# Idle TensorE products in fp32 instead of bf16, and a weight fold of eight products instead of sixteen

## The chip, the cores and the metric

The program runs on all 8 cores of one Trainium2 chip, the same code on each, each core on its own 4 of the 32 samples. The metric is the device time in microseconds of the slowest core. Nothing passes between the cores.

## The reference

Two layers, one after the other, on x of 32 samples x 64 rows x 256 columns, in fp32.

Layer 0 is a cross attention with 8 heads and 64 channels over 256 positions:

```
xn  = groupnorm(input) * gamma + beta
q   = Wq xn + bq                      k, v = split(Wkv context + bkv)
att = softmax((q s)(k s))             y = att v        (8 heads, 256 x 256 scores)
x   = input + Wo y + bo
```

Layer 1 is a recurrent layer (time mixing, then channel mixing):

```
xa  = layernorm(x); sx = shift(xa) - xa; five mixes of xa and sx through small products
w, r, k, v, g = products of the mixes with square weights
s   = a + w s, out = r (faaaa a + s)  (64 steps, 32 heads of 8)
x   = x + (groupnorm(out) * g) Wo
xc  = layernorm(x); key and receptance mixes; x = x + sigmoid(..) * (relu(..)^2 Wv)
```

## The kernel before

Each core holds its 4 samples wholly in SBUF. Every engine has its own program, written out by hand in order, and the engines are tied by semaphores; layer 0 (function `attention`) is followed on each engine by layer 1 (function `rwkv`).

**The opening.** SyncE issues, in this order, the loads of X (L375), of the context (two halves, L377) and of the last part of layer 0's parameters (L380: wv, wo, bv, bo and the identity, 322.5 KB). Then it waits for those loads, and only then issues shift, state and layer 1's 3.4 MB of parameters (L383 to L385). ScalarE issues the first two parts of layer 0's parameters (L567). Meanwhile VectorE writes zeros to the tile `idle` (L420), and TensorE runs ten *idle products* on it: `keep_clock` (L144 to L147) multiplies the zero tile by itself into a PSUM bank that nobody reads. The argument is how many products; each has 128 x 128 weights and 512 columns, all bf16. TensorE waits for `idle_set` before the first.

**The group norm and the folds.** Once X is there, VectorE makes the moments (L425, L428), TensorE averages them over the channels (L648), two idle products follow, then VectorE makes the spread (L432 to L436), TensorE averages that (L652), and two more idle products follow. Then comes the first weight fold (L658, Wq with Wk, 16 products of 64 x 64 weights and 64 columns), the fold of the bias (L663), two idle products, and the first projections (`product("qq", ...)`, L683), which need the normalised X of VectorE (L446) and the copy of the fold by ScalarE (L577).

**The second weight fold.** After the scores of unit 0 (L713) TensorE waits for the last part of the parameters and folds Wv with Wo (L770 to L774). It makes, for each of 4 pairs of heads v and each head h of the pair, the same 64 x 64 product twice, once into the upper and once into the lower 64 partitions of the bank `z_fold[h]`, since both halves are needed later. Four such products lie on four different 64 x 64 quarters of the array. Then come the scores of unit 1, a small product for the output's bias (L780), the first z product (L693), and the rest of `qq`. ScalarE copies the fold out (L620), before the exponentials of unit 0 (L588), and VectorE takes the maxima of unit 0 (L456) meanwhile. GpSimd copies the identity (L389) from the last part of the parameters.

**The loop of the attention.** 16 units follow; in each TensorE makes scores (L713), turns the probabilities (L737) and attends (L757), ScalarE makes the exponentials (L588), GpSimd scales them (L400), and VectorE and ScalarE share the copies.

**Layer 1.** TensorE has idle products in three places: nine after the first mix products (L1416), ahead of the turn of the normalised second half of the rows (`N1.turn`, L195); eight after the output products (L1454); and seven between the two turns of the second norm (L1456), each ahead of a turn that waits for VectorE's normalise (L187).

An fp32 product is two instructions on TensorE for one in the source (so the 16 products of a fold stand as x32 in the profile); a bf16 product is one.

Of the kernel before, what the change touches and what calls it, by code (L numbers as in the profile page):

```python
# [14 lines left out]
BF16 = mybir.dt.bfloat16  # L15
# [5 lines left out]
P = 128  # L21
PAIRS = B // 2
CC = 64
HP = 4
# [15 lines left out]


FIELDS0 = [("block", P), ("gamma", 1), ("beta", 1), ("wq", HP * CC), ("wk", HP * CC), ("bq", 2 * HP),
           ("wv", HP * CC), ("wo", HP * CC), ("bv", HP), ("bo", 1), ("ident", P)]
FIELDS = [*[(n, CT) for n in VECTORS],
          ("maa_w1", CT * MAA * MD), ("maa_w2", C), ("maa_w2g", C), ("decay_w1", CT * DD), ("decay_w2", C),
          *[(n, CT * C) for n in SQUARES],
# [16 lines left out]
def build(nc, dram):  # L63

    with ExitStack() as es:
# [5 lines left out]

        shared = Shared(nc, es, sb, sem)
        first = attention(nc, sb, sem, shared, dram)
        second = rwkv(nc, sb, sem, shared, dram)
        with nc.Block() as program:
# [35 lines left out]
class Shared:  # L111


    def __init__(self, nc, es, sb, sem):
        self.psum = es.enter_context(nc.psum_tensor("psum", [P, 8 * 512], FP32))
        self.banks = [self.psum[:, b * 512:(b + 1) * 512] for b in range(8)]
        self.params = sb("params_sb", [P, WIDTH])
        self.X = sb("X", [P, PAIRS, C])
        self.ident = sb("ident", [P, P])
        self.eps = sb("eps", [P, 1])  # L120
        self.idle = sb("idle", [P, 512], BF16)
        self.shift = sb("shift_sb", [P, 2, CT, B])
        self.state = sb("state_sb", [P, CT, HS, B])
        self.norm1 = Norm(sb, sem, "time")
        self.norm2 = Norm(sb, sem, "channel")
        self.gn_half = sb("gn_half", [P, 2, CT])
        self.a = sb("a", [P, CT * HS, B, L])
        self.xx = sb("xx", [P, CT, T])
        self.state_sum = sb("state_sum", [P, CT, B])
        self.constants_ready = sem("constants_ready")  # L130
        self.state_centred = sem("state_centred")
        self.decay_zeroed = sem("decay_zeroed")
        self.low_input = sem("low_input")
        self.low_product = sem("low_product")
# [6 lines left out]
        v = self.params[:, at:at + width]  # L141
        return v.rearrange("p (a b) -> p a b", a=dims[0]) if dims else v

    def keep_clock(self, nc, bank, n):  # L144

        for _ in range(n):
            nc.tensor.matmul(bank[:, :], self.idle[:, 0:P], self.idle[:, :], start=True, stop=True)  # L147


class Norm:  # L150
# [103 lines left out]
def attention(nc, sb, sem, shared, dram):  # L254

    banks, X, ident, norm1 = shared.banks, shared.X, shared.ident, shared.norm1
    p0 = sb("params0_sb", [P, WIDTH0])

    def par0(name, *dims):
        at, width = OFF0[name]  # L260
        t = p0[:, at:at + width]
        return t.rearrange("p (a b) -> p a b", a=dims[0]) if dims else t

    wq, wk, wv, wo = (par0(n, HP, CC) for n in ("wq", "wk", "wv", "wo"))
    bq, bv, block = par0("bq", HP, 2), par0("bv"), par0("block")
    SCALE = CC ** -0.5
    HALF = [slice(0, CC), slice(CC, P)]
    HALF_PAIRS = [(h, copy) for h in range(2) for copy in range(2)]
# [24 lines left out]
    turned = banks[4:6]  # L293
# [6 lines left out]
    z_fold = [b[:, 0:HP * CC].rearrange("p (v c) -> p v c", v=HP) for b in (spare, banks[6])]  # L300
# [24 lines left out]
    idle_set = sem("idle_set")  # L325
# [91 lines left out]
                    .then_inc(shared.constants_ready, 1)  # L417

    def vector(dve):
        nc.vector.memset(shared.idle[:, :], 0.0).then_inc(idle_set, 1)  # L420
        nc.vector.memset(shared.eps[:, :], EPS).then_inc(eps_set, 1)

        dve.wait_ge(loaded_x, 16)
# [88 lines left out]
        for g in range(UNITS):  # L512
            m, v = divmod(g, HP)
# [35 lines left out]
        n = 2 * QT - 1  # L549
# [91 lines left out]

    def tensor(pe):
        pe.wait_ge(idle_set, 1)
        shared.keep_clock(nc, turned[1], 10)

        pe.wait_ge(loaded0[0], 16)
        pe.wait_ge(stats_done, 2 * PAIRS)
        nc.tensor.matmul(block_mean, block, moments[:, :, 0], start=True, stop=True).then_inc(gn_means, 1)  # L648
        shared.keep_clock(nc, turned[1], 2)

        pe.wait_ge(gn_offsets, 3)
        nc.tensor.matmul(block_var, block, spread[:, :], start=True, stop=True).then_inc(gn_vars, 1)  # L652
        shared.keep_clock(nc, turned[1], 2)

        pe.wait_ge(loaded0[1], 16)
        for v in range(HP):
            for h, copy in HALF_PAIRS:
                ins = nc.tensor.matmul(qk_fold[h][HALF[copy], v, :], wq[HALF[h], v, :], wk[HALF[h], v, :],  # L658
                                       start=True, stop=True)
        ins.then_inc(qk_folded, 1)  # L660
        for v in range(HP):
            for rows in HALF:
                ins = nc.tensor.matmul(bias_fold[rows, v, :], wk[:, v, :], bq[:, v, :], start=True, stop=True)  # L663
        ins.then_inc(bias_folded, 1)
        shared.keep_clock(nc, turned[1], 2)

        def wait_taken(kind, n):

# [99 lines left out]

        wait_taken("qq", 2)
        for v in range(HP):  # L770
            for h, copy in HALF_PAIRS:
                ins = nc.tensor.matmul(z_fold[h][HALF[copy], v, :], wv[HALF[h], v, :], wo[HALF[h], v, :],
                                       start=True, stop=True)
        ins.then_inc(z_folded, 1)  # L774
        score(1)
# [2 lines left out]
        for v in range(HP):  # L778
            for rows in HALF:
                ins = nc.tensor.matmul(bias_out[rows], wo[:, v, :], bv[:, v:v + 1], start=v == 0, stop=v == HP - 1,  # L780
                                       skip_group_check=True)
# [5 lines left out]
        for g in range(UNITS):  # L787
            m, v = divmod(g, HP)
# [17 lines left out]
        attend(UNITS - 1)  # L806

    return Layer(sync, gpsimd, vector, scalar, tensor)


# [6 lines left out]
def rwkv(nc, sb, sem, shared, dram):  # L817
# [6 lines left out]
    par, banks, X, ident = shared.par, shared.banks, shared.X, shared.ident  # L824
# [40 lines left out]
    bank = [bank[:, 0:T] for bank in banks]  # L865
# [411 lines left out]
    def tensor(pe):  # L1277
# [135 lines left out]

        mix(0)
        pe.wait_ge(shared.decay_zeroed, CT)
        shared.keep_clock(nc, banks[5], 9)  # L1416
        N1.turn(nc, pe, turn1, ident, [1])
        project_low_decay(0)
        low_products(nc, pe, shared, 1, low_banks_of(shared, 1))
# [30 lines left out]
        for b in range(TT):  # L1450
            pe.wait_ge(S["gated"], b + 2)
            nc.tensor.matmul(output_bank[b], yd[:, 1, TOKENS[b]], W["Wo"][:, 1, :], start=False, stop=True)\
                .then_inc(S["output_product"], 1)
        shared.keep_clock(nc, banks[4], 8)  # L1454
        N2.turn(nc, pe, turn2[0], ident, [0])
        shared.keep_clock(nc, banks[4], 7)  # L1456
        N2.turn(nc, pe, turn2[1], ident, [1])

        def key(b):
# [26 lines left out]
        for piece in VALUES:  # L1486
            value(*piece)

    return Layer(sync, gpsimd, vector, scalar, tensor)


# [23 lines left out]
def constants0():  # L1515

    p = np.arange(P)
    block = (p[:, None] // CC == p[None, :] // CC).astype(np.float32) / np.float32(CC)
    return {"block": block, "ident": np.eye(P, dtype=np.float32)}


def tiles(a):

    return a.reshape(-1, P, a.shape[1]).transpose(1, 0, 2).reshape(P, -1)


def pack0(inputs):

    def l0(name):
        return np.asarray(inputs["L0_xattn_" + name])  # L1530

    def twice(a):
        return np.concatenate([a, a], 0)

    def by_head(w):

        pairs = w.reshape(HP, 2, CC, -1)
        full = np.zeros((HP, 2, CC, 2, w.shape[1]), w.dtype)
        for h in range(2):
            full[:, h, :, h] = pairs[:, h]  # L1540
        return tiles(full.reshape(HP * P, -1))

    f = {"wq": tiles(l0("Wq")), "wk": tiles(l0("Wkv")[:HP * P]), "wv": tiles(l0("Wkv")[HP * P:]),
         "bq": by_head(l0("bq")[:, None]), "wo": tiles(np.ascontiguousarray(l0("Wo").T)),
         "bv": l0("bkv")[HP * P:].reshape(HP, P).T,
         "gamma": twice(l0("gamma")[:, None]), "beta": twice(l0("beta")[:, None]), "bo": twice(l0("bo")[:, None]),
         **constants0()}
    return np.ascontiguousarray(np.concatenate([f[name] for name, _ in FIELDS0], 1))
# [50 lines left out]
```

## Time and profile before

| | |
|---|---|
| median of 3 runs | 116.34 us (116.19 to 119.48) |
| the profiled execution's own time | 116.79 us |
| span of its slowest core (core 7), first to last instruction | 114.8 us |
| spans of the other cores | 114.2 to 114.7 us |
| granted TensorE clock, mean of each core | 0.997 to 1.000 |
| busy: TensorE products, VectorE, ScalarE, GpSimd | 103.8, 87.4, 69.4, 45.7 us |

The profile is of the slowest core. A row of a timeline gives the start, the duration, the engine, the line and the operation; PE is a TensorE product, PEld a weight load of TensorE, which can lie beside a product. The ends of products are modelled.

### The profile page before, as it was taken

How to read it: one execution, taken by the hardware profiler on the slowest of the kernel's cores; microseconds unless marked ns; L12 is line 12 of the kernel's file. 1: busy time of each engine (PE TensorE's matmuls, PEld its weight loads, DVE VectorE, ACT ScalarE, POOL GpSimd, SP SyncE). 2: the span in 40 equal slices, each digit the busy share in tenths (PEclk: the TensorE clock that was granted, in tenths of full speed). 3: DMA queues.
4: the chain of work that ended last, by engine and by line, in shares of the span. 5: the costliest groups of instructions: out<-in, count | busy, mean ns of one | idle time of the engine just before them, and what ended most of it. 6: DMA issues, size and time to landing. Idle time of an engine off the chain costs nothing.

```text
span 114.8 us, 2647 instructions; the slowest of 8 cores (114.2 to 114.8 us)
## 1 busy us (share of the span) xinstructions
PE 103.8 (90%) x934; PEld 67.1 (58%) x934; DVE 87.4 (76%) x216; ACT 69.4 (60%) x214; POOL 45.7 (40%) x93
## 2 busy tenths in 40 slices
PE   5999997999999999999887997989999699699990
PEld 2257755666646665666545654766785465344980
DVE  0337685878787789898686689999979999598852
ACT  3016698889988998899797956152152106823830
POOL 0001066283556656388558000023949995000000
PEclk9999999999999999999999999999999999999999
DMA  2991999800000000000000000000000000000002
GB/s 58 238 185 38 230 352 319 314 12 6 0 3 6 0 0 3 6 0 0 9 0 0 0 6 0 0 0 3 0 0 0 0 6 0 0 0 0 0 0 91
DMA packets 1980, 5.40 MB, mean 47 GB/s; under 512 B 432, under 2 KB 1584, under 8 KB 1840
## 3 DMA queue, kind: packets, MB, share of 16 engines
q1 hardware_dynamic: 1680, 4.91, 15.4%
q10 hardware_dynamic: 288, 0.33, 1.1%
q8 instruction: 7, 0.11, 0.4%
q14 instruction: 5, 0.04, 0.1%
HBM read 4.98 MB, written 0.26 MB: 46 GB/s over the span
## 4 chain that ended last, share of the span: by engine, by line
PE 65%; DVE 17%; ACT 8%; issue 4%; DMA 3%; DVEq 0%; ACTq 0%
PE psum L713 13%; PE psum L757 12%; PE psum L737 8%; PE psum L147 5%; PE psum L1380 4%; PE psum L693 3%; DMA X<-x_dram 3%; DVE xj L1002 3%; ACT probs L588 3%; PE psum L683 3%; PE psum L1280 3%; DVE s L1074 3%; PE psum L1465 2%; DVE xj L994 2%; DVE a L1065 2%
## 5 line engine op out<-in xcount | busy, mean ns | idle before, releaser
L400 POOL TENSOR_SCALAR probs<-probs,recip 128x256 f32<-128x256 f32 x63 | 29.2, 482 | 23.6 <-DVE recip L462 23.5
L588 ACT ACTIVATE probs<-psum,neg_max 128x256 f32<-128x256 f32 x64 | 29.9, 482 | 0.0
L456 DVE TENSOR_REDUCE neg_max<-psum 128x4 f32<-128x1024 f32 x16 | 19.5, 1218 | 2.4 <-PE psum L713 2.4
L713 PE MATMUL psum<-cd,qq 64*128 64x256 f32 x128 | 17.9, 395 | 0.7 <-ACT probs L588 0.6
L757 PE MATMUL psum<-pT,z 128*64 128x256 f32 x128 | 17.2, 391 | 1.3 <-DVE pT L486 1.3
L757 PEld LDWEIGHTS psum<-pT,z 128*64 128x64 f32 x128 | 8.2, 136 | 9.3 <-issue 4.8
L588 ACT ACTIVATION_READ_ACCUMULATOR probs<-psum,neg_max 128x1 f32 x64 | 13.6, 212 | 0.0
L737 PEld LDWEIGHTS psum<-ident,probs 64*128 64x128 f32 x256 | 9.5, 138 | 6.6 <-issue 6.1
L147 PE MATMUL psum<-idle 128*128 128x512 bf16 x40 | 12.0, 445 | 1.2 <-DVE idle L420 1.2
L713 PEld LDWEIGHTS psum<-cd,qq 64*128 64x128 f32 x128 | 12.0, 186 | 1.8 <-issue 0.7
L486 DVE COPY pT<-psum 128x512 f32<-128x512 f32 x16 | 10.9, 682 | 2.2 <-PE psum L737 2.1
L737 PE MATMUL psum<-ident,probs 64*128 64x64 f32 x256 | 11.5, 228 | 0.8 <-DVE xa_time L473 0.5
L975 POOL TENSOR_TENSOR rs<-r,s 128x256 f32<-128x256 f32 x15 | 10.8, 734 | 2.9 <-ACT r L1196 2.0
L613 ACT COPY pT<-psum 128x512 f32<-128x512 f32 x16 | 9.4, 589 | 4.1 <-PE psum L737 4.0
L1074 DVE TENSOR_TENSOR_SCAN s<-psum,a 128x256 f32<-128x256 f32 x16 | 10.8, 686 | 0.4
L1380 PE MATMUL psum<-v,params_sb 128*128 128x256 f32 x32 | 9.8, 399 | 0.4 <-DVE a L1065 0.3
L147 PEld LDWEIGHTS psum<-idle 128*128 128x128 bf16 x40 | 4.2, 116 | 5.8 <-issue 2.2
L1380 PEld LDWEIGHTS psum<-v,params_sb 128*128 128x128 f32 x32 | 5.5, 189 | 3.1 <-DVE a L1065 1.6
L469 DVE TENSOR_SCALAR qq<-psum,qq_bias 128x256 f32<-128x256 f32 x8 | 3.7, 480 | 3.9 <-PE psum L683 3.9
L1280 PE MATMUL psum<-xj,params_sb 128*128 128x256 f32 x24 | 6.3, 383 | 0.0
L947 POOL TENSOR_TENSOR xj<-xj,xa_time 128x256 f32<-128x256 f32 x1 | 0.7, 682 | 13.5 <-DVE xj L1002 13.5
L1065 DVE TENSOR_TENSOR a<-psum,k 128x252 f32<-128x252 f32 x12 | 4.9, 407 | 1.1 <-PE psum L1380 1.0
(144 smaller groups left out, 150.8 us busy)
## 6 DMA issues: line engine op xcount, KB each, us to landing
params_sb<-params_dram SPq DMA_DIRECT2D x1, 3408.0 KB, 14.3
cd<-ctx_dram SPq DMA_DIRECT2D x2, 256.0 KB, 6.6
params_sb<-params_dram SPq DMA_DIRECT2D x1, 322.5 KB, 7.0
params_sb<-params_dram ACTq DMA_DIRECT2D x1, 260.0 KB, 5.3
X<-x_dram SPq DMA_DIRECT2D x1, 256.0 KB, 3.9
out_dram<-X SPq DMA_DIRECT2D x2, 128.0 KB, 1.7
params_sb<-params_dram ACTq DMA_DIRECT2D x1, 65.0 KB, 3.6
state_sb<-state_dram SPq DMA_DIRECT2D x1, 32.0 KB, 3.3
```

The costliest lines, as they stand in the source:

```text
L147: nc.tensor.matmul(bank[:, :], self.idle[:, 0:P], self.idle[:, :], start=True, stop=True)
L400: nc.gpsimd.tensor_scalar(row, row, recip[:, s, n:n + 1], 1.0, ALU.mult, ALU.mult)\
L456: nc.vector.tensor_reduce(neg_max[:, g % 2, :], both_scores(g), mybir.AxisListType.X, ALU.max, negate=True)\
L486: nc.vector.tensor_copy(row_half(g, 1), blocks(turned[1])).then_inc(pT_by_dve, 1)
L588: nc.scalar.activation(probs[:, g % PROBS, h, q, :], scores(g, h)[:, q * C:(q + 1) * C], ACT.Exp, bias=neg_max[:, s, n:n + 1], accum_out=s ...
L713: ins = nc.tensor.matmul(scores(g, h)[:, q * C:(q + 1) * C], qq[HALF[h], m, v, q * P:(q + 1) * P], cd[HALF[h], m, :], start=True, stop=True)
L737: ins = nc.tensor.transpose(blocks(turned[r])[:, (h * QT + k) * QT + q, :], probs[rows, g % PROBS, h, q, k * P:(k + 1) * P], ident[rows, r ...
L757: ins = nc.tensor.matmul(acc[m % 2][HALF[h]], z[:, m, k, 2 * v + h, :], pT[:, g % 2, h, k, :], start=v == 0 and k == 0, stop=v == HP - 1 a ...
L975: nc.gpsimd.tensor_tensor(rs[:, n % RING, :], r[:, c, :], s[:, n % RING, :], ALU.mult)\
L1074: nc.vector.tensor_tensor_scan(s[:, n % RING, :], factors.rearrange("p b l -> p (b l)"), a[:, n, :, :].rearrange("p b l -> p (b l)"), 0.0, ...
L1280: ins = nc.tensor.matmul(bank, w[:, ci, cols], src[:, ci, :], start=ci == 0, stop=ci == CT - 1)
L1380: nc.tensor.matmul(spread_bank(n), spread[:, t, :], v1[:, c, :], start=True, stop=True)\
```

## The change

The zero tile becomes fp32 (2 KB in a partition, not 1) and is written in two halves, each with a count of `idle_set`. `keep_clock` takes a list of column counts, one product each, and the calls are rewritten with fewer products. In layer 0's parameters, wv holds each block of 64 columns twice side by side, so that one product with 128 weight columns writes both halves of the bank; the second fold has 8 products where it had 16. The first fold (L658) stays as it was.

```
-           ("wv", HP * CC), ("wo", HP * CC), ("bv", HP), ("bo", 1), ("ident", P)]
+           ("wv", HP * 2 * CC), ("wo", HP * CC), ("bv", HP), ("bo", 1), ("ident", P)]
...
-        self.idle = sb("idle", [P, 512], BF16)
+        self.idle = sb("idle", [P, 512])
...
-    def keep_clock(self, nc, bank, n):
-
-        for _ in range(n):
-            nc.tensor.matmul(bank[:, :], self.idle[:, 0:P], self.idle[:, :], start=True, stop=True)
+    def keep_clock(self, nc, bank, *columns):
+
+        for n in columns:
+            nc.tensor.matmul(bank[:, 0:n], self.idle[:, 0:P], self.idle[:, 0:n], start=True, stop=True)
...
-        nc.vector.memset(shared.idle[:, :], 0.0).then_inc(idle_set, 1)
+        nc.vector.memset(shared.idle[:, 0:256], 0.0).then_inc(idle_set, 1)
+        nc.vector.memset(shared.idle[:, 256:512], 0.0).then_inc(idle_set, 1)
...
-        shared.keep_clock(nc, turned[1], 10)
+        shared.keep_clock(nc, turned[1], 256)
+        pe.wait_ge(idle_set, 2)
+        shared.keep_clock(nc, turned[1], 512, 512)
...
-        shared.keep_clock(nc, turned[1], 2)
+        shared.keep_clock(nc, turned[1], 256)
...
         for v in range(HP):
-            for h, copy in HALF_PAIRS:
-                ins = nc.tensor.matmul(z_fold[h][HALF[copy], v, :], wv[HALF[h], v, :], wo[HALF[h], v, :],
+            for h in range(2):
+                ins = nc.tensor.matmul(z_fold[h][:, v, :], wv_twice[HALF[h], v, :], wo[HALF[h], v, :],
                                        start=True, stop=True)
...
-        shared.keep_clock(nc, banks[5], 9)
+        shared.keep_clock(nc, banks[5], 512, 512, 128)
...
-        shared.keep_clock(nc, banks[4], 8)
+        shared.keep_clock(nc, banks[4], 512, 512)
         N2.turn(nc, pe, turn2[0], ident, [0])
-        shared.keep_clock(nc, banks[4], 7)
+        shared.keep_clock(nc, banks[4], 512, 384)
```

The call with 2 becomes one with 256 in three places (after L648, after L652, after L663). On the host, wv is packed with each block of 64 columns repeated. The views of wq, wk, wv and wo keep their layout otherwise.

## Rows read from the trace of the kernel before

**Rows 1.** The page: its head, and the granted clock and DMA rate in 40 slices

```profile
span 114.8 us, 2647 instructions; the slowest of 8 cores (114.2 to 114.8 us)
...
PEclk9999999999999999999999999999999999999999
...
GB/s 58 238 185 38 230 352 319 314 12 6 0 3 6 0 0 3 6 0 0 9 0 0 0 6 0 0 0 3 0 0 0 0 6 0 0 0 0 0 0 91
```

**Rows 2.** The chain that ended last, in order of time: start us, us, what

```profile
7.46 0.45 PE psum L147 x2
...
9.10 0.54 PE psum L147 x2
9.63 1.50 PE psum L683 x12
...
12.04 0.62 PE psum L772 x32
...
15.39 0.59 ACT z L606
```

**Rows 3.** Single lines of the kernel: durations in ns, shortest/median/longest, and first and last start

```profile
L147 PEld LDWEIGHTS psum<-idle x40: 95/98/292, 1.2 to 105.5; 128*128 128x128 bf16 x40
L147 PE MATMUL psum<-idle x40: 376/379/634, 1.2 to 105.7; 128*128 128x512 bf16 x40
...
L652 PEld LDWEIGHTS psum<-spread_sq,params_sb x2: 186/188/189, 7.1 to 7.2; 128*128 128x128 f32 x2
...
L772 PEld LDWEIGHTS psum<-params_sb x32: 129/134/135, 12.0 to 12.4; 64*64 64x64 f32 x32
...
L1380 PE MATMUL psum<-v,params_sb x32: 379/379/483, 76.8 to 94.7; 128*128 128x256 f32 x32
```

**Rows 4.** Timeline, four mix products side by side on the array: 32 x 128 weights

```profile
66.51 0.54 PEld L1295 LDWEIGHTS psum<-low,params_sb 32*128 32x128 f32 x16 [0.39 <-issue]
66.51 0.73 PE L1295 MATMUL psum<-low,params_sb 32*128 32x128 f32 x16
```

**Rows 5.** Timeline around the second fold

```profile
9.70 0.29 POOL L389 COPY ident<-params_sb 128x128 f32<-128x128 f32 x1 [9.25 <-DMA params_sb<-params_dram]
...
11.96 0.56 PEld L772 LDWEIGHTS psum<-params_sb 64*64 64x64 f32 x32 [0.33 <-issue]
11.97 0.69 PE L772 MATMUL psum<-params_sb 64*64 64x64 f32 x32
12.08 1.23 DVE L456 TENSOR_REDUCE neg_max<-psum 128x4 f32<-128x1024 f32 x1 [0.42 <-PE psum L713]
...
12.73 0.65 ACT L620 COPY wz<-psum 128x256 f32<-128x256 f32 x2 [1.07 <-PE psum L772]
13.34 0.48 ACT L588 ACTIVATE probs<-psum,neg_max 128x256 f32<-128x256 f32 x1
```

**Rows 6.** Timeline of the opening, core 7

```profile
1.19 4.45 PE L147 MATMUL psum<-idle 128*128 128x512 bf16 x10 [1.19 <-DVE idle L420]
...
5.80 0.56 PE L648 MATMUL psum<-moments,params_sb 128*128 128x2 f32 x2 [0.16 <-DVE moments L428]
...
6.22 0.68 PE L147 MATMUL psum<-idle 128*128 128x512 bf16 x2
```

**Rows 7.** Timeline of the opening, core 2: a core whose product pace rises later

```profile
5.72 1.01 PE L147 MATMUL psum<-idle 128*128 128x512 bf16 x2
...
7.51 0.40 PE L658 MATMUL psum<-params_sb 64*64 64x64 f32 x12
```

**Rows 8.** Timeline, idle products of layer 1 and the turns behind them

```profile
67.17 2.12 PE L147 MATMUL psum<-idle 128*128 128x512 bf16 x9
...
69.30 0.20 PEld L195 LDWEIGHTS psum<-ident,xh_time 128*128 128x128 f32 x2 [0.51 <-DVE xh_time L187]
...
102.38 1.89 PE L147 MATMUL psum<-idle 128*128 128x512 bf16 x8
...
104.10 0.20 PEld L195 LDWEIGHTS psum<-ident,xh_channel 128*128 128x128 f32 x2 [0.33 <-DVE xh_channel L187]
```

**Rows 9.** DMA issues: size and time from issue to landing

```profile
params_sb<-params_dram SPq DMA_DIRECT2D x1, 322.5 KB, 7.0
```

More of the change, by code:

```diff
@@ L262, in par0 @@
         return t.rearrange("p (a b) -> p a b", a=dims[0]) if dims else t
-    wq, wk, wv, wo = (par0(n, HP, CC) for n in ("wq", "wk", "wv", "wo"))
+    wq, wk, wv_twice, wo = (par0(n, HP) for n in ("wq", "wk", "wv", "wo"))
     bq, bv, block = par0("bq", HP, 2), par0("bv"), par0("block")
@@ L648, in tensor @@
         nc.tensor.matmul(block_mean, block, moments[:, :, 0], start=True, stop=True).then_inc(gn_means, 1)
-        shared.keep_clock(nc, turned[1], 2)
+        shared.keep_clock(nc, turned[1], 256)
         pe.wait_ge(gn_offsets, 3)
         nc.tensor.matmul(block_var, block, spread[:, :], start=True, stop=True).then_inc(gn_vars, 1)
-        shared.keep_clock(nc, turned[1], 2)
+        shared.keep_clock(nc, turned[1], 256)
         pe.wait_ge(loaded0[1], 16)
@@ L664, in tensor @@
         ins.then_inc(bias_folded, 1)
-        shared.keep_clock(nc, turned[1], 2)
+        shared.keep_clock(nc, turned[1], 256)
         def wait_taken(kind, n):
@@ L1541, in by_head @@
         return tiles(full.reshape(HP * P, -1))
-    f = {"wq": tiles(l0("Wq")), "wk": tiles(l0("Wkv")[:HP * P]), "wv": tiles(l0("Wkv")[HP * P:]),
+    f = {"wq": tiles(l0("Wq")), "wk": tiles(l0("Wkv")[:HP * P]), "wv": np.repeat(tiles(l0("Wkv")[HP * P:]).reshape(P, HP, 1, CC), 2, 2).reshape(P, HP * 2 * CC),
          "bq": by_head(l0("bq")[:, None]), "wo": tiles(np.ascontiguousarray(l0("Wo").T)),
```

## Prediction

> **What bounds the kernel now.** I read four views in this order. First the head of the page and the slices of the clock and of the transfers [rows 1]: one core spans 114.8 us, the granted clock shows 9 in every slice, and the transfers are over after the first fifth. So this is no kernel of memory, and the question is what lies on TensorE. Second the chain of waits in order of time [rows 2]. In the opening it runs on TensorE almost without a break from 7 us to 15.39 us: two idle products (0.45 us) before the first fold, two more (0.54 us) before the projections, the projections, the second fold (0.62 us), and so on up to the z product that ScalarE takes at 15.39 us. These are three places that the change edits, and all three are links of the chain. Third the durations of single lines [rows 3], for what one weight load and one product cost in each form. Fourth timelines of the places where the change acts [rows 4 to 8].
>
> **Part 1: idle products, time on the array.** A bf16 product of 512 columns shows 379 ns, and each of the two instructions of an fp32 product with 256 columns also shows 379 ns [rows 3]. So 256 columns in fp32 are worth two bf16 products of 512. By that the new calls are exact copies of the old time: 1280 columns for the ten (5 x 2), 256 for two in three places, 1152 for the nine, 1024 for the eight, 896 for the seven. Counted in instructions it is 26 in place of 40, but the array streams as long as before. Gain from streaming: 0.
>
> **Part 2: the first weight load of each idle call.** An fp32 load of 128 x 128 shows 188 ns and the bf16 one 98 ns [rows 3], so 0.09 us more. Inside a run of idle products the load lies under the product before it, 379 ns long, and costs nothing. It shows where nothing long runs before it: after the products with 2 columns of L652 and of L663. Both places are on the chain [rows 2], with TensorE itself late: the first fold and the projections start when the idle products are done. 2 x 0.09 = +0.18 us. Bounds: 0, if the load finds cover after all, to 0.36 us, if the second load of each pair shows too.
>
> The Trainium skill, page "TensorE: Matmul & The Clock Gate", section "Weight-path perf modes — Fast Weight Load (FWL) and DoubleRow", has a rule that speaks against this edit: the fast load of weights is on for 128 weight columns when the type is not fp32. The idle tile loses it by turning fp32. The trace agrees: 98 against 188 ns. Were the rule not to hold here, this part would be 0 and the forecast 116.8 us.
>
> **Part 3: the start.** The ten products take 4.45 us from 1.19 us, 0.44 us each, twice what they take later (1.89 us for eight, most of it 0.22 each [rows 8]): that is the 1.2 GHz level, although the clock's line reads 9 there, and the later one is 2.4 GHz. The first weight load there is longer too; allow 0.2 us. The run then ends at 5.64 + 0.2 = 5.84 us against the 5.80 us at which the average of the moments starts, which waits for VectorE [rows 6]; as the recorded end contains a tail of a modelled product, I take 0, with bounds 0 to +0.2 us. The second memset lies under the first idle product (two instructions of 0.44 us from 1.19 us; the first half is the same number of bytes as the old tile). Core 2, whose pace rises later, needs 1.01 us for the pair after L648 and starts the fold at 7.51 us [rows 7]; there the longer load counts at the slow level, some +0.2 us, but that core's span was 0.4 us shorter than core 7's, so it doesn't set the time. In core 7 the pair at 6.22 us takes 0.68 us and ends ahead of 7.07; it has room for 0.09 us.
>
> **Part 4: the idle products in layer 1.** They end close to the moment when VectorE's normalise releases the turn: the nine end at 69.29 us as recorded and the turn's load starts at 69.30 us, held by VectorE's normalise; for the eight the turn's load starts at 104.10 us, again held by VectorE [rows 8]. The new calls stream as long, their first load lies behind a product of 128 or 256 columns or costs 0.09 us in the first of the three places, where the tail is cover. I take 0 for all three, bounds -0.05 to +0.2 us.
>
> **Part 5: the second fold.** Before, 32 instructions in rounds of four, each on its own quarter of the array. The 32 loads cover 0.56 us; taking the last load's 0.134 us away leaves 0.43 us for 7 steps, 0.061 us a round [rows 3, 5]. After, there are 16 instructions in rounds of two, so again 8 rounds, but each load has 128 columns, not 64. 64 columns more cost 188 - 134 = 54 ns, so a load streams 54 ns for 64 columns and about 107 ns for 128. The nearest row of loads with 128 columns side by side is L1295: 16 loads in rounds of four cover 0.54 us, (0.54 - 0.187) / 3 = 0.118 us a round, with products no shorter than here [rows 4]. So the loads of the new fold cover 7 x 0.118 + 0.187 = 1.01 us, +0.45 us; with 0.107 us a round they cover 0.94 us, +0.38 us. I take +0.42 us. Halving the products saves nothing, as the rounds and not the instructions set the pace. Bounds: below, the pace of instructions holds (0.56 / 32 = 0.0175 us each), 16 of them 0.28 us, so -0.28 us; above, no load lies under a product, 0.107 + 0.054 = 0.161 us a round, 7 x 0.161 + 0.187 = 1.31 us, +0.75 us.
>
> Is there cover? TensorE goes on with the scores of unit 1 and then a small product that waits for ScalarE's copy of the fold. ScalarE copies the fold from 12.73 us for 0.65 us and starts the exponentials at 13.34 us, while their maxima are ready at 12.08 + 1.23 = 13.31 us [rows 5]. So ScalarE has 0.03 us of room and TensorE none: the chain goes from the fold through the z product to ScalarE's copy at 15.39 us [rows 2]. The 0.42 us pass on, and as the loop behind is a chain of TensorE too, I let them pass to the end.
>
> **Part 6: 128 KB more to load.** The last part of the parameters is 322.5 KB and took 7.0 us to land, 9.70 us being the time when GpSimd goes on [rows 5, 9]. With the 185 to 238 GB/s of the slices of that time [rows 1] 128 KB are 0.6 us more: 10.3 us, against a fold at 11.96 us. Hidden with 1.6 us to spare. If it landed in proportion (7.0 x 128 / 322.5 = 2.8 us later, 12.5 us), the fold would wait 0.5 us: the upper bound. It is the last load in its queue, so X and the context don't wait for it. SyncE issues shift, state and the large parameters 0.6 us later; they are used half a kernel later.
>
> **The sum.** +0.18 + 0 + 0 + 0.42 + 0 = +0.60 us. The profiled execution took 116.79 us with a span of 114.8 us, so it would take 117.39 us with 115.4 us. It was 0.45 us above the median of the runs, 116.34 us; on the median the sum gives 116.94, and I predict 116.9 us.
>
> **The rivals.**
> - *Instructions set the pace of the fold.* Then it gains 0.28 us, against 0.18 us of loads: 116.24 us, not slower. For it: the loads of a round follow each other closely, four in 0.06 us. Against it: L1295 has four instructions in a round too and takes 0.118 us for it. The point is whether a round of two loads with 128 columns takes under 0.06 us. Chance 0.10.
> - *Loads don't lie under products in the fold.* +0.75 + 0.18 = +0.93 us: 117.27 us. The Trainium skill, same page, section "The mechanism" on packing small matmuls, says that a load overlaps with products only when its row group differs, which in the fold would leave the two of one row group in series; that would give this number. The trace leans against it, 0.118 us a round at L1295, where a load and a product of 128 columns in series would need twice 0.107. Chance 0.13.
> - *The delay is absorbed behind the fold.* Then only the loads of part 2 remain, or less: 116.5 us. For it, ScalarE has idle time near the z product; against it, the chain. Chance 0.12.
> - *The clock.* Zeros in fp32 might be less activity to the chip than bf16, or the reverse. If the rise came only after the projections begin at 9.63 us, the TensorE work of the chain from 7.07 us on would take twice as long: about 2.5 us more, with the sum above 119.4 us. The point is a pair of idle products still at 1 us behind L652. Against it: most of this kernel is fp32 products at the full level [rows 1]. Chance 0.05. The same loss would follow if the level fell in the last idle stretch.
>
> **How the numbers follow.** The forecast has 0.60, the rivals 0.10, 0.13, 0.12 and 0.05. The range runs from the first rival's 116.2 to 117.8 us, the third part's and the fold's upper bounds together (0.75 + 0.36 + 0.2 = 1.3 us, and some for the spread of the runs). About 2% (114.0 and 118.7 us) is what a measurement of this kernel tells from no change: nothing but the clock passes it upwards, nothing that I found downwards. So faster 0.02, same 0.93, slower 0.05.
>
> **What would show it right or wrong.** The second fold's loads cover about 1.0 us, not 0.56. The scores of unit 1 start 0.6 us later than now, and so does ScalarE's z copy. The idle call before the first fold and that before the projections each take 0.09 us more. The three idle stretches of layer 1 stand at their old lengths, with VectorE releasing the turns. The identity's copy starts at 10.3 us and nothing waits for it. A fold of 0.3 us, or a span that is not longer while the fold is, would make me wrong.

## The result, and the profile after

| | before | changed |
|---|---|---|
| median of 15 runs each | 116.54 us | 116.94 us |
| ratio, 95% interval | | 1.0031 [1.0018, 1.0044] |
| the same in us (times 116.54) | | +0.36 [0.21, 0.51] |
| TensorE products and weight loads in the profile | 934 and 934 | 904 and 904 |

The changed kernel is a little slower: below the 2% that a few runs tell, but clear of zero with 15 runs on each side. The forecast was 116.9 us. Its sum, though, was +0.60 us on a median of 116.34 us, and the measured difference is +0.36 us. That 116.94 us lies so close to 116.9 us is luck: the kernel before came out at 116.54 us with more runs, and this made up for a term that was too large. The ratios here and below leave out executions that took over 1.5% more than the fastest of their kernel; the medians hold all of them.

In the profiled execution of the changed kernel cores 0 and 4 took 119.6 and 119.8 us because TensorE kept the pace of its 1.2 GHz level until 17 us there. The kernel before has such cores too, so I read cores in which the level rose early: core 7 of the changed kernel beside core 4 of the kernel before.

The spans of the changed kernel's cores (span and mean granted clock):

```profile
core 0: 119.6 us, clock 1.000
...
core 4: 119.8 us, clock 1.000
...
core 7: 114.4 us, clock 1.000
```

The opening of the kernel before, core 4, timeline of TensorE's weight loads (where a view's window ends inside a group, the group's count and duration are those up to there):

```profile
7.11 0.56 PEld L658 LDWEIGHTS psum<-params_sb 64*64 64x64 f32 x32 [0.42 <-DMA params_sb<-params_dram]
7.74 0.55 PEld L663 LDWEIGHTS psum<-params_sb 128*64 128x64 f32 x16
8.30 0.11 PEld L147 LDWEIGHTS psum<-idle 128*128 128x128 bf16 x2
8.84 1.16 PEld L683 LDWEIGHTS psum<-xn,wqk 64*128 64x128 f32 x12 [0.42 <-DVE xn L446]
10.18 0.73 PEld L713 LDWEIGHTS psum<-cd,qq 64*128 64x128 f32 x8 [0.17 <-ACT qq L597]
11.24 0.56 PEld L772 LDWEIGHTS psum<-params_sb 64*64 64x64 f32 x32 [0.33 <-issue]
11.87 0.73 PEld L713 LDWEIGHTS psum<-cd,qq 64*128 64x128 f32 x8
...
13.49 0.30 PEld L693 LDWEIGHTS psum<-wz,cd 64*128 64x128 f32 x4
```

The same stretch of the changed kernel, core 7 (L661 is the first fold, L686 the projections, L716 the scores, L775 the second fold, L696 the z product):

```profile
7.36 0.56 PEld L661 LDWEIGHTS psum<-params_sb 64*64 64x64 f32 x32 [0.33 <-issue]
7.99 0.55 PEld L666 LDWEIGHTS psum<-params_sb 128*64 128x64 f32 x16
8.55 0.30 PEld L147 LDWEIGHTS psum<-idle 128*128 128x128 f32 x2
9.18 1.16 PEld L686 LDWEIGHTS psum<-xn,wqk 64*128 64x128 f32 x12 [0.33 <-DVE xn L447]
10.52 0.73 PEld L716 LDWEIGHTS psum<-cd,qq 64*128 64x128 f32 x8 [0.17 <-ACT qq L598]
11.39 1.00 PEld L775 LDWEIGHTS psum<-params_sb 64*128 64x128 f32 x16
12.28 0.77 PEld L716 LDWEIGHTS psum<-cd,qq 64*128 64x128 f32 x8
...
13.94 0.30 PEld L696 LDWEIGHTS psum<-wz,cd 64*128 64x128 f32 x4
```

X comes in at a different time in each core: VectorE's first statistics start at 4.16 us in the one and at 4.32 us in the other. From there:

| from the statistics of X to | before, core 4 | changed, core 7 | difference |
|---|---|---|---|
| the projections' first load | 4.68 us | 4.86 us | +0.18 |
| the second fold's first load | 7.08 us | 7.07 us | -0.01 |
| the second scores' first load | 7.71 us | 7.96 us | +0.25 |
| the z product's first load | 9.33 us | 9.62 us | +0.29 |
| the last value product's load at the end of the kernel | 106.45 us | 106.76 us | +0.31 |

The reader sees three things. The 0.18 us of the two idle calls are there. They are then gone at the second fold, which I had not expected. And whatever stands at the z product stands, within 0.02 us, at the last product 97 us later. The opening is a chain, and the products behind it give nothing back. The comparison ends at that product because the last store differs from core to core: in the early cores of the kernel before the whole way from X to the end is 109.8 to 110.1 us.

The fold's loads cover 1.00 us, as forecast, and no load waits in front of them: the row of L775 has no bracket, where that of L772 has 0.33 us of idle time.

### The profile page after: what moved, and what is told of

Its sections match the earlier page's. It is cut to its first block, busy times and chain, and to the rows that moved or that the text cites. A ratio compares the mean times of both kernels' runs of the same rounds, so it can differ in the third digit from the quotient of the medians.

```text
span 119.8 us, 2588 instructions; the slowest of 8 cores (114.1 to 119.8 us)
## 1 busy us (share of the span) xinstructions
PE 109.0 (91%) x904; PEld 72.4 (60%) x904; DVE 87.9 (73%) x217; ACT 69.2 (58%) x214; POOL 46.0 (38%) x93
## 4 chain that ended last, share of the span: by engine, by line
PE 67%; DVE 16%; ACT 7%; DMA 4%; issue 3%; DVEq 0%; ACTq 0%
PE psum L716 13%; PE psum L760 12%; PE psum L740 8%; PE psum L147 7%; PE psum L686 4%; DMA X<-x_dram 4%; PE psum L1383 3%; PE psum L696 3%; DVE xj L1005 3%; ACT probs L589 3%; PE psum L1283 3%; DVE s L1077 3%; PE psum L1468 2%; DVE xj L997 2%; DVE a L1068 2%
## 5 line engine op out<-in xcount | busy, mean ns | idle before, releaser
L716 PE MATMUL psum<-cd,qq 64*128 64x256 f32 x128 | 18.7, 410 | 0.6 <-ACT probs L589 0.6
L147 PE MATMUL psum<-idle 128*128 128x512 f32 (+3 forms) x26 | 14.0, 672 | 1.2 <-DVE idle L420 1.2
L716 PEld LDWEIGHTS psum<-cd,qq 64*128 64x128 f32 x128 | 12.7, 195 | 1.8 <-issue 0.7
L1077 DVE TENSOR_TENSOR_SCAN s<-psum,a 128x256 f32<-128x256 f32 x16 | 10.8, 686 | 0.4
L147 PEld LDWEIGHTS psum<-idle 128*128 128x128 f32 x26 | 5.9, 253 | 4.5 <-issue 2.9
L686 PE MATMUL psum<-xn,wqk 64*128 64x256 f32 x32 | 6.4, 503 | 0.0
L598 ACT ACTIVATE qq<-psum,qq_bias 128x256 f32<-128x256 f32 x8 | 3.8, 475 | 3.6 <-PE psum L686 3.5
```

What stands on the lines that cost most here:

```text
L147: nc.tensor.matmul(bank[:, 0:n], self.idle[:, 0:P], self.idle[:, 0:n], start=True, stop=True)
L686: ins = nc.tensor.matmul(bank[s][:, 0:C], wqk[HALF[s], v, :, :], xn[HALF[s], p, :], start=True, stop=True)
L716: ins = nc.tensor.matmul(scores(g, h)[:, q * C:(q + 1) * C], qq[HALF[h], m, v, q * P:(q + 1) * P], cd[HALF[h], m, :], start=True, stop=True)
L1077: nc.vector.tensor_tensor_scan(s[:, n % RING, :], factors.rearrange("p b l -> p (b l)"), a[:, n, :, :].rearrange("p b l -> p (b l)"), 0.0, ...
```

## Experiments

Each run was timed in five rounds beside the kernel before and profiled. As tenths of a us are near the resolution of the times, the traces of cores whose clock rose early carry the verdicts. The numbers "X to ..." are differences of starts as in the table above; "the z product" and "the next scores" mean their first load.

**Theory.** What a step costs on TensorE depends on the tile shape of its neighbours, that is on how many rows and columns of the array each product takes. Where the shape changes, the next load waits until the last product has drained and then lies uncovered; where it stays, the load goes under the products before it. The wide fold has the shape of the scores on both sides (64 x 128 of the array), the old one (64 x 64) had not. **Rivals:** the fold's longer rounds pass on in full, as I had predicted; the idle products in fp32 or the 128 KB account for the difference.

**The fold alone.**

```diff
-            for h, copy in HALF_PAIRS:
-                ins = nc.tensor.matmul(z_fold[h][HALF[copy], v, :], wv[HALF[h], v, :], wo[HALF[h], v, :],
+            for h in range(2):
+                ins = nc.tensor.matmul(z_fold[h][:, v, :], wv_twice[HALF[h], v, :], wo[HALF[h], v, :],
```

> The kernel before with the second fold in 8 products and wv twice in the parameters; the idle products stay bf16. Theory (price of the tile's shape): the rounds of the fold take 0.39 us more, but scores, fold and scores now all use 64 x 128 tiles, so the fold's first load starts 0.19 us earlier behind the scores and the next scores' load 0.13 us earlier behind the fold. Net +0.11 us, so 1.0010 of before, and the path from X's statistics to the bias product of the output grows by 0.11 us. Rival (the fold's rounds pass on in full, as predicted): +0.42 us, 1.0036.

Ratio 0.9992 [0.9960, 1.0023], which holds +0.11 us and, at its upper edge, rules out +0.42 us. Core 0, timeline of the weight loads:

```profile
9.16 1.17 PEld L683 LDWEIGHTS psum<-xn,wqk 64*128 64x128 f32 x12 [0.42 <-DVE xn L446]
10.49 0.73 PEld L713 LDWEIGHTS psum<-cd,qq 64*128 64x128 f32 x8 [0.17 <-ACT qq L597]
11.37 1.00 PEld L772 LDWEIGHTS psum<-params_sb 64*128 64x128 f32 x16
12.26 0.77 PEld L713 LDWEIGHTS psum<-cd,qq 64*128 64x128 f32 x8
13.36 0.55 PEld L780 LDWEIGHTS psum<-params_sb 128*64 128x64 f32 x16 [0.33 <-ACT wz L620]
13.92 0.19 PEld L693 LDWEIGHTS psum<-wz,cd 64*128 64x128 f32 x2
```

Projections to fold is 2.21 us (2.40 before), fold to the next scores 0.89 us (0.63), fold to z product 2.55 us (2.25). So -0.19 and +0.30, net +0.11 us: the theory's number, and the rival's 0.42 us is out. Six of the eight cores show it; in cores 3 and 4 the scores of unit 0 start 0.17 and 0.10 us late, for a reason that the run with the bytes alone shows.

**The idle products alone** (all calls as in the changed kernel, fold and wv as before).

> All idle products as in the changed kernel (fp32, fewer), the second fold and wv as before. Theory (the first load of an fp32 idle call is uncovered behind products of 2 columns): from X's statistics to the first projection +0.18 us, layer 1 unchanged, in all +0.18 us, 1.0015. Rival A (fewer instructions help somewhere): not above 1.000. Rival B (fp32 zeros let the clock rise later): the start is longer than before by over 0.3 us on most cores.

Ratio 0.9997 [0.9975, 1.0018], too wide to tell 0.18 us from nothing. The trace tells it: core 4, whose statistics of X start at 4.28 us:

```profile
6.68 0.30 PEld L147 LDWEIGHTS psum<-idle 128*128 128x128 f32 x2
7.31 0.56 PEld L661 LDWEIGHTS psum<-params_sb 64*64 64x64 f32 x32 [0.33 <-issue]
7.94 0.55 PEld L666 LDWEIGHTS psum<-params_sb 128*64 128x64 f32 x16
8.50 0.30 PEld L147 LDWEIGHTS psum<-idle 128*128 128x128 f32 x2
9.13 0.95 PEld L686 LDWEIGHTS psum<-xn,wqk 64*128 64x128 f32 x10 [0.33 <-DVE xn L447]
```

X to the projections is 4.85 us against 4.68 us, and X to the last value product 106.63 us against 106.45 us: +0.18 us, all of it in the opening. The 0.30 us that the two loads of an idle call cover were 0.21 us before ahead of the first fold and 0.11 us ahead of the projections. Neither rival A nor B: in seven of the eight cores X to the fold is 7.25 to 7.46 us, where the kernel before has 7.08 to 7.52 us; the eighth, core 1, stayed at the low level longer, as happens in the kernel before.

**The bytes alone** (wv twice in the parameters, the fold in 16 products from the first copy).

> wv twice in the parameters (128 KB more to load), but the fold in 16 products reading the first copy only, idle products as before. Theory: the identity's copy on GpSimd starts about 0.6 to 1.3 us later and nothing waits for it, 1.000. Rival (the load costs): some +0.1 us or more, seen as TensorE waiting for the parameters before the second fold.

Ratio 1.0040 [1.0000, 1.0080]. Six of the eight cores have X to fold at 7.08 to 7.10 us as in the kernel before, and in a seventh the clock rose later. Core 3 takes 2.68 us from the projections to the fold instead of 2.40 us, and its first fold was 0.11 us late as well. Its scores of unit 0, its fold, and the loads of the context:

```profile
10.88 0.76 PEld L713 LDWEIGHTS psum<-cd,qq 64*128 64x128 f32 x8 [0.42 <-ACT qq L597]
11.97 0.56 PEld L772 LDWEIGHTS psum<-params_sb 64*64 64x64 f32 x32 [0.33 <-DMA params_sb<-params_dram]
...
L377 SPq DMA_DIRECT2D cd<-ctx_dram x2: 595/644/693, 1.2 to 2.0; - x2
...
DMA to landing us min/median/max: 7.5/8.1/8.8
```

The bracket of L772 names the DMA where the kernel before has "issue" [rows 5], but the fold lost nothing by that wait: the idle time is 0.33 us in both, and in both the load starts 0.30 us behind the start of the last product of the scores. The loss stands ahead of it. The scores start 1.59 us behind the projections instead of 1.34 us, as they wait for the context: its second half, issued at 2.0 us, landed 8.8 us later at 10.8 us, 0.1 us ahead of their load, where it lands at 9.3 us in core 4 of the kernel before. Cores 3 and 4 of the fold alone have the same wait, with the context at 10.6 and 10.1 us. In the four profiled executions with the 128 KB that are compared here (changed, fold alone, bytes alone, and both together below) the second half lands after 10 us in 11 of 32 cores; in four without (before, idle products alone, first fold wide, pair by halves) in 1 of 32. So what these bytes delay is the context, which was issued ahead of them; how they delay it no run shows.

The slowest core of this profile, core 1, lost its time elsewhere, in the last store: its last value product is on time and its end 1.6 us late. In 7 of the 12 executions core 1 or 3 is the slowest with 115.6 to 116.3 us, as core 1 is here, so the ratio comes mostly from such ends and not from the opening. The fold alone loads the same bytes and has one such execution of 12. Why, the record leaves open, and with it what the bytes cost on average.

**The first fold made wide too.** Its neighbours have other shapes. The lower half of the folded weights is made from the next head's columns, so that no more bytes are loaded; that part of the result is not the reference's.

```diff
-            for h, copy in HALF_PAIRS:
-                ins = nc.tensor.matmul(qk_fold[h][HALF[copy], v, :], wq[HALF[h], v, :], wk[HALF[h], v, :],
+            for h in range(2):
+                ins = nc.tensor.matmul(qk_fold[h][:, v, :], wq_flat[HALF[h], v * CC:v * CC + P], wk[HALF[h], v, :],
```

> The kernel before with the first fold (Wq with Wk) in 8 products of 128 weight columns; to leave the loads alone the second 64 columns are those of the next head, so the lower half of the folded weights is not what the reference needs. Its neighbours on TensorE have other tile shapes (idle products 128 x 128 before, bias fold 128 x 64 behind), so no change of shape is saved. Theory (rounds cost 0.39 us, and only equal neighbours give some back): from the fold's first load to the bias fold's first load +0.39 us, the whole +0.39 us, 1.0033. Rival (a wide fold costs 0.11 us wherever it stands, the drain behind it is shorter by itself): +0.1 to +0.25 us there.

Core 0, weight loads:

```profile
7.38 0.97 PEld L659 LDWEIGHTS psum<-params_sb 64*128 64x128 f32 x16 [0.42 <-DMA params_sb<-params_dram]
8.42 0.55 PEld L664 LDWEIGHTS psum<-params_sb 128*64 128x64 f32 x16
8.98 0.11 PEld L147 LDWEIGHTS psum<-idle 128*128 128x128 bf16 x2
```

Fold to bias fold is 1.04 us, against 7.74 - 7.11 = 0.63 us before: +0.41 us, and X to the projections is 5.09 us against 4.68 us, the same +0.41 us. The last value product comes 0.42 us later in the cores with an early clock. The same edit costs 0.41 us here and 0.11 us in the other place, so it is the neighbours.

The kernel before shows the same without any edit, wherever one line follows another. Three steps of its loop (core 4):

```profile
28.74 0.63 PEld L757 LDWEIGHTS psum<-pT,z 128*64 128x64 f32 x8 [0.33 <-issue]
29.75 0.57 PEld L737 LDWEIGHTS psum<-ident,probs 64*128 64x128 f32 x16 [0.38 <-issue]
30.34 0.76 PEld L713 LDWEIGHTS psum<-cd,qq 64*128 64x128 f32 x8
```

L757 (128 x 64) follows projections of 64 x 128. Where the shape changes there is idle time with no wait; where it stays (L737 to L713) there is none. Over all eight cores no product across a change of shape starts less than 0.304 us behind the start of an fp32 product with 256 columns (37 changes in a core, 28 of them at 0.304 to 0.315 us); without a change 27 of 34 starts are at most 0.22 us apart (core 7). That the time is a drain is my reading of this; that it hangs on the change of shape is what is shown. (Ratio of the run with the wide first fold: 1.0004 [0.9975, 1.0033]: the interval just reaches the number and tells nothing.)

**The other way round: give the idle products the neighbours' shape.** If a change of shape costs time, the idle pair ahead of the projections can save it.

```diff
-        shared.keep_clock(nc, turned[1], 2)
+        for _ in range(2):
+            for s, rows in enumerate(HALF):
+                nc.tensor.matmul(turned[s][:, :], shared.idle[rows, 0:P], shared.idle[rows, :], start=True, stop=True)
```

> The kernel before with the idle pair ahead of the projections made in two rounds of two 64 x 128 tiles (upper and lower 64 rows, bf16, 512 columns each), the shape of the projections' tiles; the time that it streams stays. Theory (a change of tile shape costs about 0.09 us of drain and the cover of the first load, 0.1 us): the projections' first load starts under the last idle product, X to the scores of unit 0 is 0.2 us shorter and the whole 0.2 us, 0.9984, with the clock as in the kernel before. Rival (the gap behind the idle products is not the shape's): nothing changes, 1.000.

116.32 us median beside 116.62 us, ratio 0.9976 [0.9964, 0.9988]: faster, clear of zero. Core 3 (statistics of X at 4.29 us):

```profile
8.43 0.11 PEld L667 LDWEIGHTS psum<-idle 64*128 64x128 bf16 x4
8.77 1.19 PEld L685 LDWEIGHTS psum<-xn,wqk 64*128 64x128 f32 x12 [0.23 <-DVE xn L446]
10.13 0.52 PEld L715 LDWEIGHTS psum<-cd,qq 64*128 64x128 f32 x6 [0.17 <-ACT qq L597]
```

The projections' load starts 0.34 us behind the idle loads, not 0.54 us (8.84 - 8.30 in the kernel before). X to the projections is 4.49 us, 0.19 us less, and X to the second fold 6.91 us, 0.17 us less. This version beats the kernel before; against the changed kernel it was not timed, but the two ratios put it ahead.

**Both together** (wide second fold, idle pair by halves).

> The second fold in 8 wide products with wv twice in the parameters, and the idle pair ahead of the projections by halves as in the run above. Theory: the two add, +0.11 - 0.2 us = -0.1 us, 0.9992; but the fold comes 0.4 us earlier against the longer load of the parameters, so in some cores it waits for them. Rival: as above, +0.11 us.

Ratio 0.9985 [0.9969, 1.0001]. Core 4: X to the projections 4.49 us, to the fold 6.72 us, to the z product 9.27 us (9.33 before), to the last value product 106.38 us (106.45). The two effects add to within 0.03 us. No core waited for the context or the parameters in this profile.

**What the idle pairs are worth.** Both pairs stand on the chain, so the obvious step is to drop them. This run and the three behind it share one comparison, in which the kernel before itself had a median of 119.53 us (fastest run 116.94 us), above the median of this run (118.97 us). So the ratios of these four say little by themselves, and I read clocks and traces.

```diff
-        shared.keep_clock(nc, turned[1], 2)
...
         ins.then_inc(bias_folded, 1)
-        shared.keep_clock(nc, turned[1], 2)
```

> The kernel before without the two idle products behind the variance product and without the two behind the bias fold; all else as before. Theory (both pairs stand on the path): the first projection starts when VectorE's first normalised half is ready, about 0.3 us earlier than before (0.5 us of idle work and switching goes at each place, the rest is then VectorE's), and this goes through to the end: -0.3 us, 0.9973. Rival (the pairs hold the clock): the granted clock rises later on several cores and the gain is lost or turns into a loss of 0.3 us and more.

The ratio is 1.0127 [1.0050, 1.0205]: the rival. Over the six executions 19 of 48 cores had a mean clock below 0.99, at least one in each; of the kernel before beside it 9 of 88 cores, none in six of eleven. The theory's number is there in the cores that kept their clock: in core 1 the projections start at 8.37 us with the statistics of X at 3.98 us, 4.39 us, 0.29 us less than before. But core 2 lost it (windows of its opening: busy time of PE, PEld, DVE, ACT and POOL, then the granted clock, the share of the DMA engines and GB/s):

```profile
5.90:9.20 3.30, 2.40 (x56) 1.74 (x56) 1.61 (x8) 1.13 (x4) 0.00 (x0) 1.00 0.98 229
9.20:12.70 3.50, 3.50 (x18) 2.87 (x20) 1.89 (x6) 1.42 (x3) 0.29 (x1) 0.51 0.05 14
12.70:16.00 3.30, 3.30 (x66) 2.25 (x62) 2.23 (x2) 2.05 (x9) 0.00 (x0) 1.00 1.08 242
```

From 9.2 to 12.7 us, behind a stretch with 2.40 us of products in 3.30 us, the clock is at 0.51, the 1.2 GHz level, and the twelve instructions of the projections took 2.83 us instead of 1.57 us; its span is 116.0 us. Core 0 is slower still with 116.7 us: there the pace was still the low one at the first fold, whose loads cover 0.95 us instead of 0.56 us. The slowest core sets the time, and one of eight is enough.

> The changed kernel without its idle product of 256 columns behind the variance product and the one behind the bias fold. Theory: the 0.18 us of uncovered loads go together with the products, so X to first projection is the same as in the run without the pairs above (about 0.5 us less than in the changed kernel), and only the fold's 0.11 us stay over it. Against the kernel before -0.2 us, 0.998. Rival (loads in fp32 cost elsewhere too): it stays over 0.2 us behind the run above.

The same loss, 1.0112 [1.0039, 1.0185], with four cores at a mean clock of 0.98 (cores 2, 3, 5 and 7). Where nothing fell before the projections, X to the projections is 4.39 us in core 7, as in the run above. So this part of the theory holds. The times can't tell whether loads in fp32 cost elsewhere, since the clock covers it, but the cores that kept their clock can: from the projections to the last value product's load cores 0 and 4 take 101.9 us, as core 0 of the fold alone does. They cost nothing elsewhere.

> The kernel before without the nine, eight and seven idle products of layer 1. Theory: the turns behind them wait for VectorE's normalise, so nothing is gained, 1.000, and the product stretches behind them are as long as before. Rival (they hold the clock): in some cores the products of the keys and values take longer, up to twice, +1 us or more.

Also the rival, and strongly: 1.0273 [1.0173, 1.0372]. Windows of core 2:

```profile
65.00:71.70 6.70, 3.78 (x42) 2.38 (x38) 6.00 (x21) 4.20 (x8) 0.00 (x0) 1.00 0.01 2
71.70:75.10 3.40, 3.40 (x26) 2.50 (x26) 2.19 (x8) 0.54 (x2) 0.00 (x0) 0.50 0.00 0
...
105.80:112.60 6.80, 5.57 (x22) 5.21 (x23) 4.12 (x13) 3.13 (x7) 0.00 (x0) 0.50 0.00 0
```

In the kernel before the same two windows stand at 1.00. All 48 cores of the six executions have a mean clock below 0.99. The idle products of layer 1 don't bound anything, and leaving them out still costs some 3 us, through the clock: the spans are 116.3 to 118.4 us here, where early cores of the kernel before have 114 to 115 us.

> The kernel before without the ten idle products at the start, the pairs kept. It prices a late rise of the clock. Theory: the level rises some 3 to 5 us later, during the projections or behind them, and the opening up to the second fold takes 2 to 3.5 us more, 1.02 to 1.03 of before. Rival: the real work and the pairs are enough to raise it in time, under +0.5 us.

1.0266 [1.0193, 1.0339], as the theory says; the spans of all eight cores are 117.9 to 118.9 us. Core 7, timeline of the products:

```profile
9.06 1.02 PE L662 MATMUL psum<-params_sb 128*64 128x2 f32 x16
10.01 1.04 PE L147 MATMUL psum<-idle 128*128 128x512 bf16 x2
10.97 2.93 PE L682 MATMUL psum<-xn,wqk 64*128 64x256 f32 x12
```

The idle pair takes 1.04 us (0.61 us at 2.4 GHz), the projections 2.93 us. The clock's column reads 1.00 there; the pace is what shows the level. X to the second fold is 10.3 to 11.3 us instead of 7.08 us. That is 3.2 to 4.2 us, more than the 2 to 3.5 us expected.

## Why the prediction was right, and where it was not

- **Streaming (part 1): right.** Equal columns, equal time. In layer 1 the first norm's turn and both turns of the second start when VectorE's normalise is done, as before (the changed kernel's core 7):

```profile
68.53 0.41 DVE L187 TENSOR_SCALAR xh_time<-X,mom_time,rstd_time 128x256 f32<-128x256 f32 x1
...
68.99 0.20 PEld L195 LDWEIGHTS psum<-ident,xh_time 128*128 128x128 f32 x2
```

  From there to the last value product's load it is 42.1 us in every core of both kernels (42.06 to 42.11 us), so part 4 was right too.

- **First loads (part 2): right in place and size.** +0.18 us forecast; 0.18 us in the changed kernel and in the idle products alone. In the place where the pair stands ahead of the projections, loads to loads is 0.63 us, 0.54 us before; in the other place the 0.09 us stand ahead of the idle loads, which start 0.22 us behind the load of the variance product instead of 0.13 us. The price follows the row: 188 against 98 ns.

- **The start (part 3): right.** From the statistics of X to the load for the averages of the moments it is 1.08 or 1.09 us in every core of both kernels.

- **The fold (part 5): the rounds right, their consequence wrong.** The loads cover 1.00 us, forecast 1.01, and the rounds alone take 0.39 us more (seven of 0.116 us instead of 0.061 us). The step that failed is the sentence that the 0.42 us pass on since TensorE has no room. I priced the fold's inside and left its edges as they were. At the front edge 0.19 us went, as the first load no longer waits for the scores to drain; at the back edge 0.13 us, as the next scores' load starts 0.02 us behind the fold's last product instead of 0.145 us. Of that 0.04 us are lost again within those scores, whose first product now stands 0.06 us behind its load. It is not ScalarE's copy that takes them: from the last product of these scores to the load for the bias it is 0.30 us in both kernels. Net, with the figures before rounding, +0.11 us: the mis-sized term is +0.42 us, measured +0.11 us. So the scores of unit 1 start 0.25 us later in the changed kernel and not 0.6 us. The row held the hint: the 0.33 us of idle time before L772 whose releaser is "issue" [rows 5] is no wait for data, it is the change of shape, and the loop of the kernel before is full of it. And the sum of the parts, 0.18 + 0.11 = 0.29 us, lies in the measured interval of 0.21 to 0.51 us, where 0.60 us lies outside.

- **The rivals.** That loads don't lie under products in the fold is refuted: the 16 loads cover 1.00 us, where loads and products in series would need 1.31 us. The rule of the Trainium skill that I gave with it ("TensorE: Matmul & The Clock Gate", "The mechanism") doesn't hold at this place: (1.00 - 0.188) / 7 = 0.116 us a round, about a load's 0.107 us. That instructions set the pace is refuted by the same row. That the delay is absorbed was nearest to the truth in size, but not in mechanism: it is absorbed at the fold's edges, not by slack of ScalarE. The clock rival didn't come true through this change: with the idle products alone in fp32 seven of eight cores had their clock as early as before, and executions above 119 us are two of 12 there, two of 15 in the changed kernel and three of 15 in the kernel before.

- **128 KB (part 6): hidden in most cores, but one sentence wrong and less room than I gave.** I had 10.3 us for the landing and 1.6 us to spare. The changed kernel's core 7:

```profile
params_sb<-params_dram SPq DMA_DIRECT2D x1, 450.5 KB, 8.5
...
11.20 0.29 POOL L389 COPY ident<-params_sb 128x128 f32<-128x128 f32 x1 [10.76 <-DMA params_sb<-params_dram]
```

  It landed at 11.2 us with the fold at 11.39 us: 0.2 us to spare, and and in no profiled core with these bytes did the fold wait for them: its load starts at most 0.12 us behind the start of the last product of the scores where the fold is wide, 0.30 us where it is narrow, the figure of the kernel before. The sentence that X and the context don't wait for these bytes is the one that failed for the context: in the same core its second half lands at 10.3 us with the scores at 10.52 us, and in three cores of the two runs with the fold and the bytes alone the scores did wait for it, 0.10 to 0.25 us.

## What to carry to other kernels

When a step on TensorE is given another tile shape, price its edges as well as its inside: look at the idle time of PEld before it and behind it whose releaser is "issue". Give filler products that hold the clock the tile shape of the work that follows, which won 0.17 us here, and look at their first load, which was 0.09 us shorter in bf16. When a load grows, look at the landings of the loads issued before it too. Before removing filler that stands on the chain, count on the slowest of eight cores losing its clock, not on the typical one.

## What the hardware showed that I had not expected

- A change of tile shape costs time at a place where nothing else waits. Counted from load to load it is 0.19 us ahead of the second fold (0.81 us from the scores' first product to the fold's first load, 1.00 us before) and 0.19 us ahead of the projections (the pair by halves); counted from product to product it is 0.10 us (0.31 us instead of 0.21 us behind 256 columns in fp32), and 0.17 us of the 0.19 us arrive at the second fold in the run with the pair by halves.
- More bytes can delay a load that was issued ahead of them in the same queue: the context landed after 10 us in 11 of 32 cores with the 128 KB, in 1 of 32 without.
- The clock is held or lost by small things. Without 0.5 us of idle products in each of two places, four of eight cores had a mean clock of 0.98 in one profiled execution, and in core 2 it stood at 0.51 from 8.7 to 12.1 us, when the projections ran; without those of layer 1 the mean was 0.956 to 0.969 in all eight cores.
- In some executions a core stays at the 1.2 GHz level up to 17 us, in both kernels, and then is 3 to 5 us late. The column of the clock reads 1.00 all the while. Why one core in one execution and not in the next, no run here shows.
